# Vision tower on one core: router ranks in bf16, positions ahead of tile experts, gathers normalised by tile, slot weights in halves

## The chip, the cores and the metric

The kernel runs on one core of a Trainium2 chip. The metric is the device time of one execution in microseconds; the time quoted for a kernel is the median of several runs.

## What is computed

Two images of 128 x 128 are cut into 256 patches each; with a class token each image has 257 tokens of 192 channels. Two layers follow. The parts that the change touches, from the reference:

```python
def _L0_ffn_ref(x, Wr, W1, b1, W2, b2):       # 16 experts, 2 per token
    probs = jax.nn.softmax(jnp.einsum('bld,ed->ble', x, Wr), axis=-1)
    top_p, top_idx = jax.lax.top_k(probs, TOP_K)
    gating = jnp.sum(jax.nn.one_hot(top_idx, N_EXPERTS) * top_p[..., None], axis=-2)
    # for each expert e: y += gating_e * (gelu(x @ W1e + b1e) @ W2e + b2e)
    return x + y

h = h + _L0_ffn_ref(_layernorm(h), ...)
h = h + _L1_attn_ref(_layernorm(h), ...)      # 12 heads of 16, plain softmax
h = h + _L1_ffn_ref(_layernorm(h), ...)

def _L1_ffn_ref(x, slots, ...):               # 64 slots, a weight matrix pair each
    # tokens are mixed into 64 slot inputs per image: y
    y = jax.nn.gelu(jnp.einsum('sio,bsi->bso', fc1_weight, y) + fc1_bias, approximate=False)
    y = jnp.einsum('sio,bsi->bso', fc2_weight, y) + fc2_bias
    return jnp.einsum('bsd,bst->btd', y, combine_w)
```

`fc1_weight` and `fc2_weight` are 37.7 MB each in float32 and are read once.

## The kernel before

The program is written engine by engine; each engine runs its list in order, and semaphores (`then_inc`, `wait_ge`) tie the lists together. The 514 tokens lie in five tiles: four of 128 patches and one with the two class tokens. `h` is the residual, `xn` its normalised form, `xT` the transposed one. `link(ins)` on DVE makes the engine wait for that instruction before the next. `stay_busy(n, b)` puts n dummy bf16 matmuls of 512 columns into bank b; nobody reads them.

*Router.* After attention 0 and a normalisation, PE computes router logits; DVE forms softmax, the top two, their one-hot masks `oh` and the sum `ohs` (L1603), then the gates (L1605 to L1608). PE counts with matmuls over a strictly lower triangular matrix and over ones how many tokens of earlier rows and tiles chose each expert (the ranks). DVE makes from them the number of 128-row tiles per expert, the expert of each of the 23 tiles (`past`, `eidf`, `eid`, L1618 to L1621) and each token's row (`base`, `rank`, `prod`, `posf`, `posi`, L1623 to L1631). SP waits for `eid` before it loads the weights of the first two tiles; POOL waits for `posi` and scatters tokens to DRAM with ten indirect DMAs; SP waits for all ten, then loads tokens of four tiles and weights 2 and 3. On PE the gates are transposed (L821), multiplied with the expert biases and, after DVE has added that to `h` (L1636), 44 dummy matmuls follow, then `turn_tokens(0)` (L834).

*Experts.* A ring of four weight buffers; PE runs fc1(j+1), turn_tokens(j+2), fc2(j); SP stores output j and then loads weights and tokens j+4.

*Gather.* POOL waits for all stores and gathers with ten indirect DMAs (L592), two per token tile, on one semaphore. DVE waits for all ten, adds them to `h` in two rounds of five (L1668), raises `s_y`, and calls `normalise(2)`: statistics, aggregate, epsilon; ACT takes the root; DVE reciprocal and five normalisings; PE transposes tile by tile; ACT copies to `xT`; then the keys of attention 1 start. On ACT `deviations(2)` (the root, once) stands ahead of `copy_tiles(2)`. On PE `stay_busy(95, 2)` stands ahead of the transposes.

*Slot experts.* The buffer `arena` is a ring of 8 places, each for the matrices of a pair of slots (1152 KB), in two quads of four. Four rounds of fc1, then four of fc2. SP issues the first eight fc1 loads right after attention 0's projection (L459), the others when PE frees a quad (`s_free`). In fc2 (L508 to L514 on SP) one load brings both slots of a pair, PE waits for the whole quad and then does the even slots and the odd slots (24 matmuls each); DVE adds each into `Y2` under a mask. Five matmuls, the last adds and the store end the program.

In the profile a float32 matmul is shown as two passes.

## Time and profile before

| | us |
|---|---|
| three timed runs, median (lowest to highest) | 752.93 (752.54 to 757.40) |
| the profiled execution | 750.35 |
| its span, first to last instruction | 748.5 |
| PE busy | 556.7 (74%) |
| DVE busy | 309.9 (41%) |
| ACT busy | 223.4 (30%) |
| POOL busy | 123.8 (17%) |

Times within the trace count from the start of the span. Busy time includes the dummy matmuls. "Granted clock" (PEclk) is TensorE's clock as a share of 2.4 GHz; 0.50 is its lower level, 1.2 GHz; its mean over the span is 0.831. A time in brackets behind a row is the engine's idle time ahead of it, with what ended it.

### The profile page before, as it was taken

To read this page: it belongs to the slowest core of one execution; us is meant where nothing else is said; L and a number is where in the kernel's file an instruction comes from. 1 tells how busy PE (TensorE), PEld (TensorE's weight loads), DVE (VectorE), ACT (ScalarE), POOL (GpSimd) and SP (SyncE) were. 2 spreads that over 40 slices of the span, in tenths; PEclk is the share of its full clock that TensorE was granted. 3 is DMA by queue.
4 is the path that set the end of the run, shared out by engine and by line. 5 is a ranking of instruction groups with operands and counts; after the bars stand their busy time and mean duration, and the time that the engine had idled before them with its cause. 6 is when DMAs were issued, how large, how long until landed. Compare 5 with 4: busy or idle time off the path is not lost.

```text
span 748.5 us, 11071 instructions
## 1 busy us (share of the span) xinstructions
PE 556.7 (74%) x3881; PEld 399.3 (53%) x3881; DVE 309.9 (41%) x1100; ACT 223.4 (30%) x722; POOL 123.8 (17%) x157
## 2 busy tenths in 40 slices
PE   1969888657628887898988988989799355574564
PEld 1636654435417556898988646969544011242332
DVE  5289789998971530111111045756453000100001
ACT  0465465765743211433342112524140000000000
POOL 0051843686730031000000310000000000000000
PEclk9978786655657969999999989999788777868778
DMA  8400000001000697999898110000001999999992
GB/s 192 150 1 1 0 1 0 2 0 35 0 0 2 263 357 204 232 246 256 215 239 219 51 38 1 1 0 0 1 0 51 427 426 426 423 421 422 422 422 115
DMA packets 54523, 117.18 MB, mean 157 GB/s; under 512 B 7484, under 2 KB 36696, under 8 KB 50392
## 3 DMA queue, kind: packets, MB, share of 16 engines
q1 hardware_dynamic: 53592, 115.18, 44.7%
q0 software_dynamic: 896, 1.58, 0.7%
q8 instruction: 17, 0.28, 0.2%
q14 instruction: 18, 0.15, 0.1%
HBM read 111.04 MB, written 5.71 MB: 156 GB/s over the span
## 4 chain that ended last, share of the span: by engine, by line
PE 39%; DMA 24%; DVE 19%; ACT 5%; issue 5%; SPq 5%; POOL 3%; DVEq 0%; POOLq 0%; ACTq 0%
PE bank L599 35%; DMA arena<-in_fc 14%; DMA OT<-expert_rows 7%; ACT arena L1106 2%; DVE arena L1431 2%; DVE arena L1459 2%; DVE arena L1463 2%; PE bank L946 2%; POOL expert_rows L586 1%; POOL L L592 1%; DVE arena L1511 1%; DVE L L1697 1%; SPq L514 1%; DMA b1c<-in_b1e 1%; SPq L466 1%
## 5 line engine op out<-in xcount | busy, mean ns | idle before, releaser
L599 PE MATMUL bank<-arena,L 128*32 128x192 f32 x768 | 50.2, 442 | 36.2 <-DMA arena<-in_fc 36.2
L599 PE MATMUL bank<-arena,v 128*32 128x384 f32 x384 | 44.0, 624 | 35.6 <-DMA arena<-in_fc 35.6
L1242 ACT ACTIVATE OT<-bank,b1c 128x128 f32<-128x128 f32 x138 | 40.7, 365 | 98.8 <-PE bank L599 98.8
L599 PE MATMUL bank<-cstb 128*128 128x512 bf16 (+1 forms) x262 | 65.7, 412 | 1.6 <-DVE h L1636 1.6
L599 PEld LDWEIGHTS bank<-arena,L 128*32 128x32 f32 x768 | 31.4, 149 | 54.9 <-DMA arena<-in_fc 39.0
L599 PE MATMUL bank<-arena,qf 64*128 64x257 f32 (+1 forms) x144 | 39.9, 559 | 17.2 <-ACT qf L1060 9.6
L599 PEld LDWEIGHTS bank<-arena,v 128*32 128x32 f32 x384 | 14.2, 136 | 65.2 <-DMA arena<-in_fc 39.8
L599 PEld LDWEIGHTS bank<-cstb 128*128 128x128 bf16 (+1 forms) x262 | 26.8, 105 | 36.5 <-issue 9.1
L1641 DVE COPY OT<-bank 96x256 f32<-96x256 f32 x23 | 9.7, 421 | 86.2 <-PE bank L834 86.2
L599 PE MATMUL bank<-PT,v 128*64 128x128 f32 (+1 forms) x192 | 24.1, 396 | 27.4 <-ACT PT L1060 27.4
L599 PE MATMUL bank<-xT,wq 96*128 96x128 f32 (+5 forms) x224 | 40.7, 342 | 2.1 <-ACT vcb L1060 0.9
L1845 DVE SCALAR_TENSOR_TENSOR L<-bank,v,L 128x192 f32<-128x192 f32 x16 | 6.7, 418 | 80.9 <-PE bank L599 80.9
L599 PEld LDWEIGHTS bank<-xT,wq 96*128 96x128 f32 (+1 forms) x224 | 35.7, 216 | 7.7 <-issue 1.7
L599 PE MATMUL bank<-OT,v 96*128 96x128 f32 x288 | 34.3, 276 | 1.0 <-DVE OT L1641 1.0
L599 PEld LDWEIGHTS bank<-arena,qf 64*128 64x128 f32 (+1 forms) x144 | 22.0, 255 | 24.1 <-ACT qf L1060 10.4
L599 PEld LDWEIGHTS bank<-OT,v 96*128 96x128 f32 x288 | 33.6, 192 | 1.5 <-DVE OT L1641 1.5
L599 PEld LDWEIGHTS bank<-PT,v 128*64 128x64 f32 x192 | 15.5, 197 | 34.8 <-ACT PT L1060 31.4
L592 POOL DMA_INDIRECT L<-expert_out,posi x10 | 9.4, 940 | 138.8 <-DMA expert_out<-neg 136.1
L1263 ACT ACTIVATE neg<-bank,v 128x257 f32<-128x257 f32 x48 | 22.3, 472 | 32.8 <-DVE v L1704 32.8
L599 PE MATMUL bank<-OT,L 96*128 96x128 f32 x264 | 31.3, 275 | 0.0
L599 PEld LDWEIGHTS bank<-OT,L 96*128 96x128 f32 x264 | 30.9, 192 | 0.0
L1106 ACT ACTIVATE arena<-neg,arena 128x257 bf16<-128x257 f32 x52 | 25.7, 499 | 9.5 <-DVE arena L1427 6.8
(315 smaller groups left out, 1070.4 us busy)
## 6 DMA issues: line engine op xcount, KB each, us to landing
arena<-in_fc SPq DMA_DIRECT2D x64, 1152.0 KB, 11.4
v<-in_w1e SPq DMA_DIRECT2D x12, 576.0 KB, 5.0
w2e<-in_w2e SPq DMA_DIRECT2D x12, 576.0 KB, 5.9
L<-in_w1e SPq DMA_DIRECT2D x11, 576.0 KB, 4.8
neg<-in_w2e SPq DMA_DIRECT2D x11, 576.0 KB, 5.9
expert_rows<-hb SPq DMA_DIRECT2D x1, 2208.0 KB, 12.5
OT<-expert_rows SPq DMA_DIRECT2D x23, 96.0 KB, 5.3
expert_out<-neg SPq DMA_DIRECT2D x23, 96.0 KB, 2.2
```

What stands on the lines that cost most here:

```text
L466: e = sp.value_load(eid[0:1, j:j + 1] if isinstance(j, int) else eid[0:1, ds(j, 1)], min_val=0, max_val=E - 1)
L514: sp.dma_start(arena[:, n * SLOT:(n + 1) * SLOT].rearrange("p (s n) -> p s n", s=2), f2[ds(2 * (RING * i + n), 2)].rearrange("s p n -> p s ...
L592: nc.gpsimd.indirect_dma_start(yg[0:rows(t), t, k, :], None, ys, bass.IndirectOffsetOnAxis(posi[0:rows(t), k, t:t + 1], 0)).then_inc(s_gat ...
L599: return nc.tensor.matmul(o, l, r, start=start, stop=stop, **kw)
L946: i = nc.tensor.transpose(bank[:, 4 + u % 2, (hd % 2 * 2 + k) * P:(hd % 2 * 2 + k + 1) * P], PR1[:, hd, k * P:(k + 1) * P], ident)
L1106: i = nc.scalar.activation(signs[:, n, :], negs[t % 3][:, first + n, :], ACT.Sign, scale=-1.0, bias=thr[:, first + n:first + n + 1], accum ...
L1242: nc.scalar.activation(hT[n % 2][:, m, :], bank[:, 2 * (n % 2) + m // 3, (m % 3) * P:(m % 3 + 1) * P], ACT.Gelu, bias=b1c[:, n, m:m + 1]). ...
L1263: i = nc.scalar.activation(PR1[:, hd, :], bank[:, hd % 2 + 2 * (u % 2), 0:NT], ACT.Exp, bias=nmx1[:, u % 2, hd % 2:hd % 2 + 1], accum_out= ...
L1431: nc.vector.tensor_scalar(above[:, hd, :], neg_[:, hd, :], thr[:, hd:hd + 1], -AIM, ALU.is_gt, ALU.add, accum_out=exc[:, hd:hd + 1])
L1459: masked[hd] = mark(stt(W[:, hd % 4, :], neg_[:, hd, :], thr[:, hd:hd + 1], neg_[:, hd, :], ALU.is_gt, ALU.subtract, reverse1=True))
L1463: found[hd - 1] = mark(nc.vector.max(m8[:, hd - 1, :], W[:, (hd - 1) % 4, :]))
L1641: nc.vector.tensor_copy(xgT[n % 2], bank[0:KP, 4 + n % 2, 0:KD * P].rearrange("p (k n) -> p k n", k=KD)).then_inc(s_gx, 1)
```

## The change

Five things are edited.

1. `ohs` is bf16, and so are copies of the triangular matrix and of ones; the ranks take 7 matmuls in place of 20, the ones matmul for tile q writing all later tiles and the total at once. `stay_busy(14, 7)` ahead of them becomes `stay_busy(8, 7)`.
2. On DVE the positions are computed ahead of the tile experts, and the gates behind both.
3. Each token tile's gathers have a semaphore of their own; DVE adds, takes statistics, waits for ACT's root and normalises tile by tile. ACT takes root and copy in turn for each tile. `stay_busy(95, 2)` becomes `stay_busy(60, 2)`.
4. SP issues the first eight fc1 loads after `s_y`, behind four small loads.
5. An fc2 load brings one slot (576 KB); four even ones signal `s_half`, four odd ones `s_slot`. PE waits for each half by itself, with `stay_busy(6, 7)` between.

Besides, semaphores of three short chains between DVE and ACT are merged into one each, without an instruction more or less.

```diff
-        ohs = sb("ohs", [P, TILES, E])
+        ohs = sb("ohs", [P, TILES, E], BF16)
...
-            sp.wait_ge(s_prps, TILES)
-            for n in range(RING):
-                sp.dma_start(arena[:, n * SLOT:(n + 1) * SLOT], f1[n].rearrange("s p f -> (s p) f")).then_inc(s_slot[n // 4], 16)
...
             sp.dma_start(b2R, a["b2R"]).then_inc(s_sl, 16)
+            for n in range(RING):
+                sp.dma_start(arena[:, n * SLOT:(n + 1) * SLOT], f1[n].rearrange("s p f -> (s p) f")).then_inc(s_slot[n // 4], 16)
...
-                for n in range(RING):
-                    if n % 4 == 0:
-                        sp.wait_ge(s_free[n // 4], i + PAIRS // RING)
-                    sp.dma_start(arena[:, n * SLOT:(n + 1) * SLOT].rearrange("p (s n) -> p s n", s=2),
-                                 f2[ds(2 * (RING * i + n), 2)].rearrange("s p n -> p s n")).then_inc(s_slot[n // 4], 16)
+                for quad in range(RING // 4):
+                    sp.wait_ge(s_free[quad], i + PAIRS // RING)
+                    for odd, landed in enumerate((s_half, s_slot)):
+                        for n in range(4 * quad, 4 * quad + 4):
+                            at = n * SLOT + odd * MF * D
+                            sp.dma_start(arena[:, at:at + MF * D],
+                                         f2[ds(2 * (RING * i + n) + odd, 1)].rearrange("s p n -> p (s n)")
+                                         ).then_inc(landed[quad], 16)
...
-                                                 bass.IndirectOffsetOnAxis(posi[0:rows(t), k, t:t + 1], 0)).then_inc(s_gath, 16)
+                                                 bass.IndirectOffsetOnAxis(posi[0:rows(t), k, t:t + 1], 0)).then_inc(s_gath[t], 16)
...
-            stay_busy(14, 7)
+            stay_busy(8, 7)
             pe.wait_ge(s_msk, 1)
-            for t in range(TILES):
-                for q in range(t + 1):
-                    mm(bank[:, 5, t * E:(t + 1) * E], const("below" if q == t else "ones", rows(q)), ohs[0:rows(q), q, :],
-                       q == 0, q == t)
+            ranks = lambda lo, hi: bank[:, 5, lo * E:hi * E]
+            mm(ranks(0, 4), belowb[:, :], ohs[:, 0:4, :].rearrange("p t e -> p (t e)"), True, False, skip_group_check=True)
+            mm(ranks(4, 5), belowb[0:B, :], ohs[0:B, 4, :], False, False, skip_group_check=True)
             for q in range(TILES):
-                i = mm(bank[:, 5, TILES * E:(TILES + 1) * E], const("ones", rows(q)), ohs[0:rows(q), q, :], q == 0,
-                       q == TILES - 1)
+                later = TILES - q
+                i = mm(ranks(q + 1, TILES + 1).rearrange("p (t e) -> p t e", t=later), onesb[0:rows(q), :],
+                       ohs[0:rows(q), q, :].unsqueeze(1).to_broadcast([rows(q), later, E]),
+                       False, q == TILES - 1, skip_group_check=True)
             i.then_inc(s_rkps, 1)
...
-            stay_busy(95, 2)
+            stay_busy(60, 2)
...
-                    pe.wait_ge(s_slot[quad], 64 * g + 64 * (PAIRS // RING + 1))
                     for odd in range(2):
+                        if odd:
+                            pe.wait_ge(s_slot[quad], 64 * g + 64 * (PAIRS // RING + 1))
+                        else:
+                            pe.wait_ge(s_half[quad], 64 * g + 64)
...
                         i.then_inc(s_free[quad] if odd else s2_f2, 1)
+                        if not odd:
+                            stay_busy(6, 7)
...
-            deviations(2)
-            copy_tiles(2)
+            for t in range(TILES):
+                act.wait_ge(s_var, 3 + t)
+                nc.scalar.activation(sm[:, 1, t:t + 1], sm[:, 0, t:t + 1], ACT.Sqrt).then_inc(s_std, 1)
+                act.wait_ge(s_xtps, 2 * TILES + t + 1)
+                copy(xT[:, :, cols(t)],
+                     bank[0:KP, t, 0:KD * P].rearrange("p (k n) -> p k n", k=KD)[:, :, 0:rows(t)]).then_inc(s_xt, 1)
...
+            nc.vector.tensor_copy(belowb[:, :], const("below"))
+            nc.vector.tensor_copy(onesb[:, :], const("ones"))
...
-            dve.wait_ge(s_gath, 16 * TOPK * TILES)
-            for k in range(TOPK):
-                for t in range(TILES):
-                    i = stt(h[0:rows(t), t, :], yg[0:rows(t), t, k, :], top[0:rows(t), t, k:k + 1], h[0:rows(t), t, :],
-                            ALU.mult, ALU.add)
-                link(i)
-            dve.sem_inc(s_y, 1)
-
-            normalise(2)
+            for t in range(TILES):
+                dve.wait_ge(s_gath[t], 16 * TOPK)
+                for k in range(TOPK):
+                    link(stt(h[0:rows(t), t, :], yg[0:rows(t), t, k, :], top[0:rows(t), t, k:k + 1], h[0:rows(t), t, :],
+                             ALU.mult, ALU.add))
+                if t == TILES - 1:
+                    dve.sem_inc(s_y, 1)
+                link(nc.vector.bn_stats(stats[:, t, :], h[:, t, :]))
+                link(nc.vector.bn_aggr(mv[:, t, :], stats[:, t, :]))
+                ts(sm[:, 0, t:t + 1], mv[:, t, 1:2], EPS, None, ALU.add).then_inc(s_var, 1)
+                dve.wait_ge(s_std, 3 + t)
+                link(nc.vector.reciprocal(sm[:, 2, t:t + 1], sm[:, 1, t:t + 1]))
+                ts(xn[:, t, :], h[:, t, :], mv[:, t, 0:1], sm[:, 2, t:t + 1], ALU.subtract, ALU.mult).then_inc(s_xn, 1)
```

How the order on the engines moves is shown at three places, with the waits of each row in brackets. On DVE in the router, before, from the gates' last instruction to the sum into `h`:

```order
L1608 TENSOR_TENSOR gate<-gate 128x80 [waits vector_chain]
L1611 TENSOR_TENSOR filled<-bank,cst 128x80 [waits expert_ranks_in_psum]
...
L1618 TENSOR_TENSOR past<-ends,cst 1x368 [waits vector_chain]
L1620 TENSOR_REDUCE eidf<-past 1x23 [waits vector_chain]
L1621 TENSOR_SCALAR eid<-eidf 1x23 [waits vector_chain]
L1623 TENSOR_TENSOR base<-ends,ntile 128x16
...
L1631 CAST posi<-posf 128x10 [waits vector_chain]
L1633 TENSOR_TENSOR h<-h,xn 128x960
```

and in the changed kernel:

```order
L1623 TENSOR_TENSOR filled<-bank,cst 128x80 [waits expert_ranks_in_psum]
...
L1638 CAST posi<-posf 128x10 [waits vector_chain]
L1640 TENSOR_TENSOR past<-ends,cst 1x368
...
L1643 TENSOR_SCALAR eid<-eidf 1x23 [waits vector_chain]
L1646 TENSOR_SCALAR gate<-oh,top 128x16
...
L1649 TENSOR_TENSOR gate<-gate 128x80 [waits vector_chain]
L1651 TENSOR_TENSOR h<-h,xn 128x960
```

The positions have moved ahead of the tile experts, and the gates from before the wait for the ranks to behind both. On ACT, behind the last expert's GELU, before (the root of all five tiles, then five copies):

```order
L1064 ACT_TABLE_LOAD
L1064 ACTIVATE sm<-sm 128x5 [waits variances_ready]
L1060 ACTIVATE xT<-bank 96x2x128 [waits transposed_tiles_in_psum] x4
L1060 ACTIVATE xT<-bank 96x4 [waits transposed_tiles_in_psum]
L1060 ACTIVATE wq<-bank 96x514 [waits keys1_in_psum] x2
```

and in the changed kernel:

```order
L1263 ACT_TABLE_LOAD
L1263 ACTIVATE sm<-sm 128x1 [waits variances_ready]
L1072 ACTIVATE xT<-bank 96x2x128 [waits transposed_tiles_in_psum]
...
L1263 ACTIVATE sm<-sm 128x1 [waits variances_ready]
L1072 ACTIVATE xT<-bank 96x4 [waits transposed_tiles_in_psum]
L1072 ACTIVATE wq<-bank 96x514 [waits keys1_in_psum] x2
```

Root and copy now alternate, so that every root but the first stands behind a copy, which waits for PE. On PE, the first quad of a round of fc2, before:

```order
L599 MATMUL bank<-arena,L 32x192 [waits ring_quad_landed_0]
L599 MATMUL bank<-arena,L 32x192 x47
L599 MATMUL bank<-arena,L 32x192 [waits ring_quad_landed_1]
L599 MATMUL bank<-arena,L 32x192 x47
L1040 REGISTER_ALU
```

and in the changed kernel:

```order
L605 MATMUL bank<-arena,L 32x192 [waits ring_quad_even_slots_landed_0]
L605 MATMUL bank<-arena,L 32x192 x23
L605 MATMUL bank<-cstb 128x512 x6
L1052 REGISTER_ALU
L605 MATMUL bank<-arena,L 32x192 [waits ring_quad_landed_0]
L605 MATMUL bank<-arena,L 32x192 x23
```

Half of a quad's matmuls now wait for half of its loads, with six dummy matmuls between the halves.

## Rows read from the trace of the kernel before

**Rows 1.** The page: chain of work that ended last, by engine.

```profile
PE 39%; DMA 24%; DVE 19%; ACT 5%; issue 5%; SPq 5%; POOL 3%; DVEq 0%; POOLq 0%; ACTq 0%
```

**Rows 2.** Timeline, router stage: start us, us, engine, line, operation, out<-in, count.

```profile
260.77 6.60 PE L599 MATMUL bank<-ohs,cst 128*128 128x16 f32 x40 [2.32 <-DVE ohs L1603]
...
262.13 0.24 DVE L1608 TENSOR_TENSOR gate<-gate 128x80 f32<-128x80 f32 x1
...
267.41 0.24 DVE L1611 TENSOR_TENSOR filled<-bank,cst 128x80 f32<-128x80 f32 x1 [5.04 <-PE bank L599]
...
268.87 0.53 DVE L1618 TENSOR_TENSOR past<-ends,cst 1x368 f32<-1x368 f32 x1
...
270.08 0.15 DVE L1623 TENSOR_TENSOR base<-ends,ntile 128x16 f32<-128x16 f32 x1
...
271.32 0.17 DVE L1631 CAST posi<-posf 128x10 uint32<-128x10 f32 x1
...
274.36 11.02 PE L599 MATMUL bank<-cstb 128*128 128x512 bf16 x44 [1.57 <-DVE h L1636]
```

**Rows 3.** Timeline, first expert tiles, engine PE.

```profile
287.97 0.42 PE L834 MATMUL bank<-cst,OT 128*96 128x128 f32 x2 [2.58 <-DMA OT<-expert_rows]
...
295.71 0.42 PE L834 MATMUL bank<-cst,OT 128*96 128x128 f32 x2 [0.18 <-DMA b1c<-in_b1e]
```

**Rows 4.** Timeline from the last expert tile to the keys.

```profile
417.90 20.67 PE L599 MATMUL bank<-cstb 128*128 128x512 bf16 x95
...
421.01 1.00 POOL L592 DMA_INDIRECT L<-expert_out,posi  x1 [136.09 <-DMA expert_out<-neg]
...
432.28 0.87 POOL L592 DMA_INDIRECT L<-expert_out,posi  x1 [0.30 <-issue]
434.52 3.48 DVE L1668 SCALAR_TENSOR_TENSOR h<-L,top,h 128x192 f32<-128x192 f32 x10 [16.07 <-DMA L<-expert_out,posi]
...
439.59 0.44 DVE L1336 BATCH_NORM_AGGREGATE mv<-stats 128x2 f32<-128x6 f32 x5
...
440.74 1.54 DVE L1342 TENSOR_SCALAR xn<-h,mv,sm 128x192 f32<-128x192 f32 x5
...
443.74 2.85 PE L599 MATMUL bank<-xT,wq 96*96 96x257 f32 x6 [0.38 <-ACT xT L1060]
```

**Rows 5.** Groups by shape, 434 to 445 us: count | busy us, mean ns | idle.

```profile
L1668 DVE SCALAR_TENSOR_TENSOR h<-L,top,h 128x192 f32<-128x192 f32 x8 | 2.8, 414 | 16.1 <-DMA L<-expert_out,posi 16.1
```

**Rows 6.** Windows, slot weights, fc1 then fc2; last three: PEclk, DMA share, GB/s.

```profile
590.90:612.90 22.00, 11.38 (x97) 3.50 (x98) 0.56 (x1) 0.00 (x0) 0.00 (x0) 0.81 1.01 429
...
679.50:702.00 22.50, 11.30 (x196) 7.44 (x200) 1.84 (x5) 0.00 (x0) 0.00 (x0) 0.81 1.02 423
```

**Rows 7.** Timeline of two fc2 quads.

```profile
694.44 0.42 DVE L1845 SCALAR_TENSOR_TENSOR L<-bank,v,L 128x192 f32<-128x192 f32 x1 [8.45 <-PE bank L599]
696.39 0.42 DVE L1845 SCALAR_TENSOR_TENSOR L<-bank,v,L 128x192 f32<-128x192 f32 x1 [1.53 <-PE bank L599]
...
735.43 6.99 PE L599 MATMUL bank<-arena,L 128*32 128x192 f32 x96 [5.40 <-DMA arena<-in_fc]
739.66 0.42 DVE L1845 SCALAR_TENSOR_TENSOR L<-bank,v,L 128x192 f32<-128x192 f32 x1 [9.04 <-PE bank L599]
742.59 0.42 DVE L1845 SCALAR_TENSOR_TENSOR L<-bank,v,L 128x192 f32<-128x192 f32 x1 [2.52 <-PE bank L599]
```

**Rows 8.** Windows: behind the ranks, ahead of the keys, in the last quad.

```profile
264.00:267.40 3.40, 3.40 (x16) 3.25 (x16) 0.00 (x0) 0.00 (x0) 0.00 (x0) 0.50 1.01 426
...
441.10:443.70 2.60, 2.19 (x10) 1.64 (x10) 1.18 (x6) 1.59 (x5) 0.00 (x0) 0.50 0.44 168
...
739.00:741.00 2.00, 2.00 (x32) 1.26 (x28) 0.42 (x1) 0.00 (x0) 0.00 (x0) 0.50 0.00 0
```

**Rows 9.** Timeline, first fc1 group, engine PE.

```profile
572.05 7.92 PE L599 MATMUL bank<-arena,v 128*32 128x384 f32 x96
```

**Rows 10.** Chain of waits: the store of the last expert tile.

```profile
418.49 1.61 DMA expert_out<-neg
```

More of the change, by code:

```diff
@@ L182, in vit_tower @@
         failed = sb("failed", [1, 1], U32)
+        belowb = sb("belowb", [P, P], BF16)
+        onesb = sb("onesb", [P, P], BF16)
         bads = take(1, P)
@@ L380, in vit_tower @@
         s_yst = [sem(f"expert_out_stored_{n}") for n in range(NB)]
-        s_gath, s_y = sem("expert_out_gathered"), sem("experts_added")
+        s_gath = [sem(f"expert_out_gathered_{t}") for t in range(TILES)]
+        s_y = sem("experts_added")
         s_aw = sem("attn1_weights_landed")
@@ L398, in vit_tower @@
         s_slot = [sem(f"ring_quad_landed_{n}") for n in range(RING // 4)]
+        s_half = [sem(f"ring_quad_even_slots_landed_{n}") for n in range(RING // 4)]
         s_free = [sem(f"ring_quad_free_{n}") for n in range(RING // 4)]
@@ L996, in _ @@
             stay_busy(8, 0)
-            pe.wait_ge(s2_d, 1)
+            pe.wait_ge(s2_dm, 3)
             for t in range(4):
@@ L1296, in _ @@
             copy_tiles(3)
-            act.wait_ge(s2_mx, 1)
+            act.wait_ge(s2_dm, 1)
             for b in range(B):
@@ L1300, in _ @@
                                          accum_out=rs[0:S, b:b + 1])
-            i.then_inc(s2_exp, 1)
-            act.wait_ge(s2_csub, 1)
-            nc.scalar.activation(lgc, lgc, ACT.Exp).then_inc(s2_cexp, 1)
+            i.then_inc(s2_dm, 1)
+            act.wait_ge(s2_cm, 1)
+            nc.scalar.activation(lgc, lgc, ACT.Exp).then_inc(s2_cm, 1)
             act.wait_ge(s2_hb, 1)
@@ L1616, in _ @@
             link(nc.vector.tensor_reduce(ends[:, :], upto[:, :, :], AX.X, ALU.add))
-            link(tt(past[:, :, :], ends[0:1, :].unsqueeze(1).to_broadcast([1, MT, E]),
-                    const("tile", 1).unsqueeze(2).to_broadcast([1, MT, E]), ALU.is_le))
-            link(nc.vector.tensor_reduce(eidf[:, :], past[:, :, :], AX.X, ALU.add))
-            ts(eid[:, :], eidf[:, :], E - 1.0, None, ALU.min).then_inc(s_eid, 1)
             link(tt(base[:, :], ends[:, :], ntile[:, :], ALU.subtract))
@@ L1631, in _ @@
             nc.vector.tensor_copy(posi[:, :, :], posf[:, :, :]).then_inc(s_pos, 1)
+            link(tt(past[:, :, :], ends[0:1, :].unsqueeze(1).to_broadcast([1, MT, E]),
+                    const("tile", 1).unsqueeze(2).to_broadcast([1, MT, E]), ALU.is_le))
+            link(nc.vector.tensor_reduce(eidf[:, :], past[:, :, :], AX.X, ALU.add))
+            ts(eid[:, :], eidf[:, :], E - 1.0, None, ALU.min).then_inc(s_eid, 1)
+            for t in range(TILES):
+                ts(gate[:, t, :], oh[:, 0, t, :], top[:, t, 0:1], None, ALU.mult)
+                i = ts(gate2[:, t, :], oh[:, 1, t, :], top[:, t, 1:2], None, ALU.mult)
+            link(i)
+            tt(gate[:, :, :], gate[:, :, :], gate2[:, :, :], ALU.add).then_inc(s_gate, 1)
             link(tt(h[:, :, :], h[:, :, :], xn[:, :, :], ALU.add))
@@ L1664, in _ @@
             dve.wait_ge(s_scat, 16 * TOPK * TILES)
-            dve.wait_ge(s_gath, 16 * TOPK * TILES)
-            for k in range(TOPK):
-                for t in range(TILES):
-                    i = stt(h[0:rows(t), t, :], yg[0:rows(t), t, k, :], top[0:rows(t), t, k:k + 1], h[0:rows(t), t, :],
-                            ALU.mult, ALU.add)
-                link(i)
-            dve.sem_inc(s_y, 1)
-            normalise(2)
+            for t in range(TILES):
+                dve.wait_ge(s_gath[t], 16 * TOPK)
[10 more added lines that the diff above has]
+                ts(xn[:, t, :], h[:, t, :], mv[:, t, 0:1], sm[:, 2, t:t + 1], ALU.subtract, ALU.mult).then_inc(s_xn, 1)
+            dve.wait_ge(s_xn, 3 * TILES)
             dve.wait_ge(s_xt, 3 * TILES)
```

43 lines of the change are left out of this document (20 added, 23 removed).

## The prediction

> **What bounds the kernel now.** I read the chain of work that ended last first, by engine [rows 1]: PE holds 39% of it, DMA 24%, DVE 19%. No engine bounds the whole span; it is a run of stages in which engines hand small results to each other, and a last stage in which weights stream. So I priced the change stage by stage, in the timeline around the places it touches, and took the wait that ends last at each.
>
> *Router.* PE's 20 float32 rank matmuls (40 passes) run from 260.77 for 6.60 us; DVE waits for them and begins `filled` at 267.41 [rows 2]. From there DVE goes through the tile experts to the row positions, done at 271.32 + 0.17 = 271.49. POOL then scatters in ten steps, SP loads tokens, and PE, idle for 2.58 us, turns the first tile's tokens at 287.97 [rows 3]. Beside this runs a second path: gates, their transposes, the gated bias, the sum into `h`, then 44 dummy matmuls from 274.36 for 11.02 us, to 285.38 [rows 2]. The scatter path ends last, by 2.6 us only.
>
> *Gather.* After the last expert tile PE runs 95 dummy matmuls from 417.90 for 20.67 us, to 438.57. POOL starts its ten gathers at 421.01, the last at 432.28; only when this has landed does DVE start, at 434.52, and then sums, normalises, PE transposes, ACT copies, and the keys begin at 443.74 [rows 4].
>
> *Slot experts.* DMA moves 429 GB/s in the fc1 stretch and 423 in the fc2 stretch with a busy share of 1.01 to 1.02 [rows 6]. PE needs at most 6.99 us for a quad of four pairs [rows 7], whose loads take 11.2, and waits for the next. What is not hidden is what follows the last landing: PE starts at 735.43, DVE's last sum at 742.59, 7.16 us later, the first half of it at the lower clock, 0.50 [rows 7, 8].
>
> **The change, part by part.**
>
> *Ranks and positions.* The ranks become 7 bf16 matmuls, which this trace lacks. From below, 48 float32 passes of 32 rows took 1.95 us at full clock (694.44 to 696.39, [rows 7]), 0.04 each, so 0.3 for seven; from above seven at the mean of the old ones (6.60/40 = 0.165), 1.2. The old ones have the same 128 rows to load, part of them at half clock; I take 0.8, nearer to them. `filled` starts at about 261.6 in place of 267.4. The gates no longer sit before it, which costs nothing there. Positions also pass the tile experts (268.87 to 270.08, 1.2 us), so the chain from `filled` to positions falls from 4.08 to 2.87 us. Positions are ready near 264.5: 7.0 us earlier (6.4 to 7.1).
>
> That gain is not all passed on. DVE now does the tile experts (1.3 us) and then the gates after the positions; the gates took 1.7, from beside the first rank matmul to 262.13 + 0.24. So gates at 267.4 to 267.5; before, they were early, but PE's transposes of them came behind the ranks, at 267.37. Gated bias, sums and the 44 dummy matmuls, which stay, then end at 285.5, as before, since PE has idled and I keep its clock at the 0.50 it has there now [rows 8]. The tokens have landed at 281.0. What is late next is PE itself: it reaches the first turn at 285.5 in place of 287.97. 2.45 us, and 0.18 us more because PE's wait before the first expert output, 0.18 in [rows 3], ends too: weights 2 and 3 are issued 7 us earlier. **2.6 us.** Expert tiles then follow at the old pace, as each pair's weights are loaded only when a pair is done. SP also no longer has the eight slot loads ahead of the expert weights; the tokens, not the weights, were what the first tile waited for, so this is worth nothing. Moved behind `s_y`, they take eight times 2.8 us of DMA from 438 on and are wanted at 572 [rows 9]; the second attention, which issues no load in between, hides them.
>
> *Gathers by tile.* Two gathers make a tile, 2.5 us apart per tile, and the last lands at 434.5. One tile costs DVE: two sums that wait for each other, 0.414 each [rows 5] and 0.03 between; statistics, no longer than a sum, 0.4; from the aggregate to the normalising 439.59 to 440.74, less four aggregates of 0.08, 0.85 (ACT's root is in it); and 0.29 until the next tile's first sum can follow the normalising (1.54 less one of 0.37, by four). 2.4 us, from [rows 4]. It just keeps up with the gathers. But the order on ACT is root, copy, root, copy, and the copy of tile 0 waits for PE's transposes, which stand behind the 60 dummy matmuls: 417.90 + 60 x 0.2176 = 430.95. So tile 1's root can start only at 431.8 (0.85 taken for transposes and copy), while DVE has waited for it since 428.6. From there DVE runs 2.4 us a tile: tile 2 starts at 432.55, tile 3 at 434.95, tile 4 at 437.35; tile 4 is normalised at 439.4 + 0.4, transposed and copied, and the keys start at 440.5. **3.2 us** (2.4 to 4.0 for 0.2 us more or less per tile). Without that hold it would be 6.0. The 35 dummy matmuls dropped cost nothing by themselves: PE is at clock 0.50 ahead of the keys today too [rows 8].
>
> *Slot halves.* Bytes and packet length (4608 bytes) stay; a quad is now 8 loads of 576 KB, even slots first. The last even half lands 5.6 us before the last odd one. PE works it off then, and after the last landing does only the odd half. At full clock 48 passes take 1.95 us (694.44 to 696.39), at half clock 4.23 (735.43 to 739.66) [rows 7]. The new six dummy matmuls follow the even half: from -5.6, at half clock 4.2 us, to -1.4, then six of 0.21 to 0.43 us: they end between 0.1 us before and 1.2 after the landing, and the clock is up by then: the quad whose first half ended at 694.44 did the second half at full clock, and in the last quad the second half took 2.93 us, of which some 1.8 were still at half clock (1.8/4.23 + 1.1/1.95 = 1), so it rose near 741.5, 6 us after PE's start. I take a slip of 0.5, the odd half at full clock, and 0.15 of handover: 0.5 + 1.95 + 0.15 = 2.6 in place of 7.16. **4.6 us.**
>
> Against it stands the price of 32 more loads. From below nothing. From above: in fc2 each load has twice the packets of fc1 at half the length, and the rate is 423 in place of 429 GB/s [rows 6], for a quad of 4.72 MB 11.16 in place of 11.00 us, 0.16; the same again for twice as many loads is 1.3 us over eight quads. I take 0.3, near the lower end, because the packets, which set the rate, do not change. SP now issues eight per quad; a quad is free some 4 us sooner after its landing than before, and a whole other quad (11.2 us) is in flight meanwhile, so the issues stay hidden.
>
> The Trainium skill speaks against this part: "DMA: Bandwidth & Descriptors", section "Anatomy of one DMA — SWDGE (gpsimd) path", gives each DMA a fixed cost of about 2.0 us whatever its size, which, were it unhidden, would be an estimated 64 us for 32 loads. By that rule this part would lose; the trace here shows quads following each other at full rate, so the fixed part is overlapped with the loads behind it.
>
> *The merged semaphores* remove no instruction of work: nothing.
>
> **Sum.** 2.6 + 3.2 + 4.6 - 0.3 = 10.1 us. The profiled execution took 750.35 us (span 748.5); it would take 740.25. The three timed runs have a median of 752.93, 2.6 us above it, so I forecast 752.93 - 10.1 = **742.8 us**.
>
> **Rivals.**
> 1. *The tail stays cold.* Clock 0.50 through the last quad: even half to -1.4, six dummies at 0.43 to +1.2, odd half 4.23: 5.6 us after the landing, the gain there is 1.5 and not 4.6. For it: in the last quad of [rows 7] the clock rose only after 6 us. Against: in the quad before 694.44 it was up within its first half. 745.9 us.
> 2. *The gather pipeline isn't held by ACT*, or catches up faster than 2.4 us a tile: 6.0 in place of 3.2, 740.0 us. Against: ACT's program order.
> 3. *The router keeps the full clock*, so that the path of gated bias from 267.4 to 274.36 sheds 2 us and the 44 dummies take 9.4: PE is free at 282, and 3.5 us more of the scatter gain arrives: 739.3 us. Against: in [rows 8] the clock is already down behind the ranks, and now PE idles longer.
> 4. *Slower: the fixed part of a load shows.* Nearest row: a 96 KB store lands 1.6 us after its issue [rows 10], of which its bytes at 422 GB/s are 0.2; so up to 1.4 us per added load, 32 x 1.4 = 45 us: 788 us. It decides from (10.1 + 0.3)/32 = 0.33 us per load on. Against: [rows 6], where successive loads leave no gap.
>
> **How the numbers follow.** About 1% (7.5 us) is what a measurement of this kernel can tell from no change: faster means below 745.4, slower above 760.5. Forecast 0.60, rival 1 0.16, rival 2 0.11, rival 3 0.07, rival 4 0.06. Faster: nearly all of the forecast (0.57) and rivals 2 and 3: 0.75. Same: rival 1 and the forecast's upper edge (1.3 us for loads, 4.0 against 2.4 in the gather): 0.19. Slower: rival 4, 0.06. The range runs from below rivals 2 and 3 (738) to rival 1 with the dearer loads (745.9 + 1.0, rounded up to 747.5).
>
> **What would show it.** Positions about 7 us earlier, but the first turn only 2.5 us earlier and right behind the 44 dummy matmuls, without the wait for DMA. DVE waiting for ACT in tile 1 of the gather until the 60 dummies end, and the keys 3.2 us nearer to the last expert tile. 11.0 to 11.2 us from quad to quad, still at 420 GB/s, and under 3 us from PE's first pass on the last odd half to the last sum. I am wrong if the quads stretch beyond 11.3 us, if PE's clock shows 0.50 in the last odd half, or if the eight slot loads show up as a wait at the first fc1 quad.

## The result and the profile after

| us | before | changed |
|---|---|---|
| timed runs, median (lowest to highest), four each | 753.48 (752.54 to 757.40) | 744.19 (743.60 to 746.29) |
| the profiled execution | 750.35 | 746.29 |
| its span | 748.5 | 744.4 |
| mean granted clock over the span | 0.831 | 0.833 |

The ratio of the times is 0.9886, with a 95% interval of 0.9844 to 0.9927. The medians differ by 9.3 us. Ratios leave out executions that ran over 1.5% above their kernel's fastest, and need not equal the quotient of two medians. The two profiles differ by only 4.1 us, since the one of before (750.35) is below all four timed runs and the one of the changed kernel is the highest of its four. So I cut both spans at the same instructions (DVE's `ohs`; its first write of an expert output, `neg`; the last such write; PE's first matmul for the keys; SP's first slot load that waits for PE; PE's start on the last landed matrices; the last sum) and compare piece by piece; "repeat" is the same changed kernel profiled again.

| from - to, us | before | changed | repeat |
|---|---|---|---|
| start - `ohs` (attention 0, router logits) | 260.47 | 264.72 | 265.02 |
| `ohs` - first expert output (router) | 37.69 | 35.81 | 34.52 |
| first expert output - last expert output | 119.94 | 119.73 | 119.90 |
| last expert output - keys (gather) | 25.64 | 22.37 | 22.37 |
| keys - first slot load that waits for PE (attention 1) | 132.58 | 134.34 | 132.37 |
| first such load - last matrices landed (slot stream) | 159.11 | 159.22 | 159.07 |
| last matrices landed - last sum (tail) | 7.16 | 2.32 | 2.32 |
| last sum - end | 5.91 | 5.89 | 5.93 |

In the first pair, the three edited pieces give 1.88 + 3.27 + 4.84 = 9.99 us, and the others take 5.9 us back, 4.25 of it ahead of `ohs`. Those 4.25 don't come from the edits: among the experiments below, b2_halves_only has the code of before up to `ohs` and reached it at 265.69 us, and b1_whole_pairs has the changed code there and reached it at 260.51.

*Router.* Timeline of the changed kernel (start us, us, engine, line, operation; in brackets the idle time ahead), answering to [rows 2] and [rows 3]:

```profile
265.02 0.31 PE L605 MATMUL bank<-ohs,belowb 128*128 128x64 bf16 x2 [1.93 <-DVE ohs L1621]
265.26 0.39 PE L605 MATMUL bank<-ohs,onesb 128*128 128x80 bf16 x5
...
265.69 0.24 DVE L1623 TENSOR_TENSOR filled<-bank,cst 128x80 f32<-128x80 f32 x1 [0.73 <-PE bank L605]
...
268.41 0.17 DVE L1638 CAST posi<-posf 128x10 uint32<-128x10 f32 x1
...
271.49 1.12 PE L828 MATMUL bank<-cst,gate 128*16 128x128 f32 x5 [5.83 <-DVE gate L1649]
...
278.95 12.02 PE L605 MATMUL bank<-cstb 128*128 128x512 bf16 x43 [1.97 <-DVE h L1654]
290.80 0.38 PE L841 MATMUL bank<-cst,OT 128*96 128x128 f32 x2
```

`posi` is done 3.86 us after `ohs` begins, against 11.02 before: 7.16 us earlier. The first turn comes with no wait, right behind the dummies. But the dummies take longer here than the 11.02 us of before: 12.0 us for the 43 that the trace has, and some 12.4 with the missing one, since the idle time ahead of them is 0.4 us more than the 1.57 of the other profiles. Windows of the same profile (us, busy of PE, PEld, DVE, ACT, POOL, then granted clock, DMA share, GB/s), the first half of the dummies and the rest:

```profile
279.00:285.00 6.00, 6.00 (x17) 2.17 (x17) 0.00 (x0) 0.00 (x0) 2.44 (x3) 0.57 0.62 197
285.00:291.00 6.00, 6.00 (x30) 2.77 (x28) 0.00 (x0) 0.00 (x0) 0.00 (x0) 1.00 0.84 224
```

PE now stands still for 5.83 us while DVE does positions, tile experts and gates. The first 6 us of the dummies had the clock at 0.77 in the kernel before and at 0.78 in the repeat of the changed kernel, in this order:

```profile
274.40:280.40 6.00, 6.00 (x22) 2.44 (x23) 0.00 (x0) 0.00 (x0) 4.48 (x6) 0.77 1.04 279
279.00:285.00 6.00, 6.00 (x22) 2.50 (x23) 0.00 (x0) 0.00 (x0) 2.70 (x3) 0.78 0.66 199
```

The pause of 5.83 us is the same in all eight profiles with this router code, and the 44 dummies took 10.96 to 11.13 us in five of them and 12.4 to 12.6 in three. So the pause by itself doesn't make them longer; what does is open.

*Gather.* Timeline, answering to [rows 4]: DVE ends tile 0, does tile 1 and begins tiles 2, 3 and 4; ACT's copy and root stand between.

```profile
420.27 12.90 PE L605 MATMUL bank<-cstb 128*128 128x512 bf16 x58
...
431.53 0.15 DVE L1692 TENSOR_SCALAR sm<-mv 128x1 f32<-128x1 f32 x1
...
433.01 0.38 PE L616 MATMUL bank<-cst,xn 128*96 128x128 f32 x2
...
433.43 0.38 ACT L1072 ACTIVATE xT<-bank 96x256 f32<-96x256 f32 x1 [4.27 <-PE bank L616]
433.71 0.19 ACT L1263 ACTIVATE sm<-sm 128x1 f32<-128x1 f32 x1
433.93 0.16 DVE L1694 RECIPROCAL sm<-sm 128x1 f32<-128x1 f32 x1 [2.24 <-ACT sm L1263]
...
434.42 0.88 DVE L1686 SCALAR_TENSOR_TENSOR h<-L,top,h 128x192 f32<-128x192 f32 x2
...
436.87 0.86 DVE L1686 SCALAR_TENSOR_TENSOR h<-L,top,h 128x192 f32<-128x192 f32 x2
...
439.30 0.84 DVE L1686 SCALAR_TENSOR_TENSOR h<-L,top,h 2x192 f32<-2x192 f32 x2
...
442.63 3.71 PE L605 MATMUL bank<-xT,wq 96*96 96x257 f32 x8 [0.35 <-ACT xT L1072]
```

This is the hold that the prediction described: DVE has tile 1's variance at 431.68 and gets the root at 433.9, because ACT's copy of tile 0 stands ahead of it and waits for a transpose behind the 60 dummies. After it, a tile takes 2.45 and 2.43 us.

*Tail.* Timeline of the last quad, answering to [rows 7]:

```profile
730.61 3.46 PE L605 MATMUL bank<-arena,L 128*32 128x192 f32 x48 [3.45 <-DMA arena<-in_fc]
...
734.41 1.39 PE L605 MATMUL bank<-cstb 128*128 128x512 bf16 x5 [0.33 <-issue]
...
736.19 2.16 PE L605 MATMUL bank<-arena,L 128*32 128x192 f32 x48 [0.39 <-DMA arena<-in_fc]
738.51 0.42 DVE L1868 SCALAR_TENSOR_TENSOR L<-bank,v,L 128x192 f32<-128x192 f32 x1 [3.87 <-PE bank L605]
```

Even half at the lower clock, dummies done 0.39 us before the landing, odd half in 2.16 us; from PE's first pass on it to the last sum 2.32 us. The windows below show fc1 and fc2, answering to [rows 6], and the even half and the odd half, answering to [rows 8]; the stream kept its rate.

```profile
590.90:612.90 22.00, 12.04 (x103) 3.83 (x99) 0.56 (x1) 0.00 (x0) 0.00 (x0) 0.81 1.01 429
679.50:702.00 22.50, 13.97 (x202) 8.26 (x204) 1.84 (x5) 0.00 (x0) 0.00 (x0) 0.85 1.02 422
731.00:734.00 3.00, 3.00 (x44) 1.73 (x36) 0.00 (x0) 0.00 (x0) 0.00 (x0) 0.55 1.02 421
...
736.20:738.40 2.20, 2.15 (x48) 1.45 (x48) 0.00 (x0) 0.00 (x0) 0.00 (x0) 1.00 0.00 0
```

### The profile page after: what moved, and what is told of

It reads as the page before. It is cut to its first block, busy times and chain, and to the rows that moved or that the text cites. A ratio compares the mean times of both kernels' runs of the same rounds, so it can differ in the third digit from the quotient of the medians.

```text
span 744.4 us, 11114 instructions
## 1 busy us (share of the span) xinstructions
PE 552.0 (74%) x3836; PEld 393.9 (53%) x3855; DVE 313.7 (42%) x1110; ACT 224.2 (30%) x726; POOL 123.9 (17%) x157
## 4 chain that ended last, share of the span: by engine, by line
PE 41%; DMA 23%; DVE 21%; SPq 5%; issue 5%; ACT 5%; DVEq 0%; POOL 0%; ACTq 0%; POOLq 0%
PE bank L605 37%; DMA arena<-in_fc 14%; DMA OT<-expert_rows 7%; DVE arena L1447 3%; DVE arena L1475 2%; SPq L519 2%; ACT arena L1118 2%; DVE arena L1479 2%; PE bank L953 2%; DVE arena L1527 1%; DVE L L1720 1%; DVE arena L1466 1%; SPq L467 1%; PE bank L841 1%; ACT arena L1072 1%
## 5 line engine op out<-in xcount | busy, mean ns | idle before, releaser
L605 PE MATMUL bank<-arena,L 128*32 128x192 f32 x768 | 42.2, 379 | 28.6 <-DMA arena<-in_fc 27.4
L605 PE MATMUL bank<-arena,qf 64*128 64x257 f32 (+1 forms) x144 | 42.7, 596 | 15.5 <-ACT qf L1072 9.6
L605 PEld LDWEIGHTS bank<-arena,L 128*32 128x32 f32 x768 | 27.0, 125 | 43.7 <-DMA arena<-in_fc 33.4
L605 PE MATMUL bank<-xT,wq 96*128 96x128 f32 (+5 forms) x224 | 43.3, 357 | 2.1 <-ACT vcb L1072 0.9
L605 PEld LDWEIGHTS bank<-xT,wq 96*128 96x128 f32 (+1 forms) x224 | 37.5, 225 | 8.5 <-issue 1.7
## 6 DMA issues: line engine op xcount, KB each, us to landing
arena<-in_fc SPq DMA_DIRECT2D x32, 1152.0 KB, 11.7
expert_rows<-hb SPq DMA_DIRECT2D x1, 2208.0 KB, 12.6
```

The lines of the kernel that those rows point to most:

```text
L605: return nc.tensor.matmul(o, l, r, start=start, stop=stop, **kw)
```

## The experiments

Ratios are to the kernel before, with 95% intervals; the kernel before was timed beside each. Edits are to the changed kernel unless said otherwise. Stage times come from one profile each and show causes that the whole time, with intervals of some 2 to 7 us to either side, can't.

**The changed kernel again** (a1_repeat).

> The changed kernel once more, unedited. My account of the first pair of profiles is that the edited stages gave 10.1 us (router with experts 2.1, gather 3.3, tail 4.8, stream -0.1) and that 6.0 us were lost in stages without an edit, where TensorE's clock lay otherwise (4.25 ahead of the expert choices, 1.75 between the keys of attention 1 and the first fc1 load of the ring). If that loss is chance, the repeat comes out at 9 to 11 us under the kernel before, and the time up to the expert choices varies between profiles of the same code. If the edits cause it (rival: moved loads or fewer dummy matmuls ahead of it), the repeat shows the same 4.25 and 1.75 us again.

745.09 us (nine runs, 743.34 to 749.22), ratio 0.9909 (0.9878 to 0.9939). The stages are the last column of the table above: tail, stream and gather are the same to 0.15 us; the router and attention 1 are not. By the medians it is 8.0 us below the kernel before, less than the 9 to 11 that were expected if the loss in the unedited stages was chance, and in its profile the span up to `ohs` is long again. The router differs by the dummies, which here took as long as before:

```profile
278.99 10.99 PE L605 MATMUL bank<-cstb 128*128 128x512 bf16 x44 [1.57 <-DVE h L1654]
```

**The tail: whole pairs back** (b1_whole_pairs), and **halves alone, on the kernel before** (b2_halves_only).

```diff
@@ b1_whole_pairs, SP
-                for quad in range(RING // 4):
-                    sp.wait_ge(s_free[quad], i + PAIRS // RING)
-                    for odd, landed in enumerate((s_half, s_slot)):
...
+                    sp.dma_start(arena[:, n * SLOT:(n + 1) * SLOT].rearrange("p (s n) -> p s n", s=2),
+                                 f2[ds(2 * (RING * i + n), 2)].rearrange("s p n -> p s n")).then_inc(s_slot[n // 4], 16)
@@ b1_whole_pairs, PE
-                        if not odd:
-                            stay_busy(6, 7)
```

> The changed kernel with fc2 loads of whole pairs and without the dummies between the halves (the other edits stay). Theory: only the tail changes, 2.3 us from the last landing to the last sum back to 5.7 to 7.2; from the first fc1 load of the ring to the last landing 159.1 us as with halves, so an added load costs nothing. Rival: halved loads cost 0.16 us a quad, then 157.8 us here.

> The kernel before with only the fc2 loads halved and the six dummies between the halves. Theory: 4.8 us less than before, all of it behind the last landing (7.16 to 2.3 us); router (28.0 us from ohs to the first turn), gather (25.6 us) and the stage from the keys to the first fc1 load (132.6 us in the one profile so far) as before. If that last stage comes out at 134 us or so here too, where neither the loads nor the gather are edited, its 1.75 us in the changed kernel were chance.

b1_whole_pairs: 750.98 us, ratio 0.9937 (0.9903 to 0.9970). b2_halves_only: 751.87 us, ratio 0.9942 (0.9900 to 0.9985), so 4.4 us by itself. The last quad of b1_whole_pairs, timeline and windows:

```profile
732.37 6.84 PE L602 MATMUL bank<-arena,L 128*32 128x192 f32 x96 [5.55 <-DMA arena<-in_fc]
...
739.37 0.42 DVE L1860 SCALAR_TENSOR_TENSOR L<-bank,v,L 128x192 f32<-128x192 f32 x1 [2.36 <-PE bank L602]
```

```profile
732.00:738.00 6.00, 5.63 (x72) 3.48 (x76) 0.42 (x1) 0.00 (x0) 0.00 (x0) 0.50 0.00 0
738.00:740.00 2.00, 1.36 (x33) 0.76 (x23) 0.42 (x1) 0.00 (x0) 0.00 (x0) 1.00 0.00 0
```

The tail is 7.00 us again, 4.68 more than in the changed kernel; b2_halves_only has 2.31. By the ratios, the tail part alone (b2_halves_only) gives 0.6% and the rest of the change without it (b1_whole_pairs) 0.6%, together 1.2%, where the whole change gives 1.1%. The stream takes 158.92 and (before) 159.11 us without the 32 added loads and, in eleven profiles, 159.07 to 159.32 with them: at most 0.4 us, 0.013 per load. The twelfth, b2_halves_only, took 160.5. Its last five quads took 55.9 us, against 55.8 before and 56.0 in the changed kernel, so the loads aren't slower there; what it lost, it lost in one stretch of 8 us:

```profile
666.00:670.00 4.00, 4.00 (x58) 2.20 (x60) 0.31 (x1) 0.00 (x0) 0.00 (x0) 0.82 1.02 421
670.00:678.00 8.00, 5.55 (x106) 3.33 (x98) 1.43 (x4) 0.00 (x0) 0.00 (x0) 0.98 0.96 330
```

In this profile PE did the first even half and the six dummies at the lower clock, in 4.07 and 2.27 us, and freed the first quad so late that SP issued its next loads at 670.3 us, 2.6 us before those in flight had landed; that was 4.0 us in the kernel before and 5.2 in the changed one. So the issues were not always hidden. That the late issue caused the drop in the rate is likely, but not shown by a run. The Trainium skill, "DMA: Bandwidth & Descriptors", section "Anatomy of one DMA — SWDGE (gpsimd) path", puts a fixed part of about 2.0 us on each DMA, for DMAs issued from GpSimd; the loads here are issued from SP. The estimate of 64 us that the prediction weighed is not in these traces: at most 0.4 us came in eleven profiles. The section "Rules for kernel authors" of the same page of the Trainium skill advises to issue a DMA early, so that its fixed cost overlaps, and the traces agree with that: at 4.0 and 5.2 us ahead the rate held, at 2.6 it did not.

**No dummies between the halves** (a5_no_dummies).

```diff
-                        if not odd:
-                            stay_busy(6, 7)
```

> The changed kernel without the six dummy matmuls between the halves of a quad. Theory: they keep the clock up for the last odd half; without them that half runs partly at 0.50, so last landing to last sum takes 2.5 to 4.5 us in place of 2.3. Rival: the clock stays up by itself across a gap of a few us, 2.3 us remain. The stream of loads takes 159 us either way.

748.17 us, ratio 0.9882 (0.9842 to 0.9922). Last halves and the output matmuls, timeline; and the windows of the same:

```profile
741.64 4.07 PE L605 MATMUL bank<-arena,L 128*32 128x192 f32 x48 [3.43 <-DMA arena<-in_fc]
746.33 3.66 PE L605 MATMUL bank<-L,v 128*128 128x192 f32 x10 [0.63 <-DVE L L1866]
```

```profile
741.60:745.80 4.20, 4.07 (x48) 2.17 (x48) 0.00 (x0) 0.00 (x0) 0.00 (x0) 0.50 0.00 0
746.00:750.00 4.00, 3.66 (x10) 2.50 (x10) 1.71 (x5) 0.00 (x0) 0.00 (x0) 0.50 0.00 0
```

Tail 4.22 and end 7.64 in place of 2.31 and 5.93: here the six dummies are worth 3.6 us, half of it in the output matmuls behind, and splitting alone gives 7.0 - 4.2 = 2.8. But this is one profile of a long execution (755.3 us, mean clock 0.815, where the median is 748.17), and the whole time doesn't separate this kernel from the changed one. The other profiles hold more, as no dummies stand between an odd half and the next even one. In the eleven with halves and dummies, 51 halves began after 3.3 to 3.6 us of waiting: 7 took 2.16 us, 11 took 4.06 or 4.07, and their mean is 3.45. 51 others began within 0.9 us of PE's last work, and all took 2.16. So for the last half the dummies are worth 0 to 1.9 us, 1.3 on the mean, and a5_no_dummies shows the dear end of it; what they are worth in the output matmuls is shown once, 1.7 us.

**ACT's order in the gather** (a4_roots_first), **fewer dummies there** (a3_gather42) and **the gather part undone** (e1_gather_undone: sums over all tiles, one root, 95 dummies).

```diff
@@ a4_roots_first, ACT
                 nc.scalar.activation(sm[:, 1, t:t + 1], sm[:, 0, t:t + 1], ACT.Sqrt).then_inc(s_std, 1)
+            for t in range(TILES):
                 act.wait_ge(s_xtps, 2 * TILES + t + 1)
@@ a3_gather42, PE
-            stay_busy(60, 2)
+            stay_busy(42, 2)
```

> The changed kernel with ACT's five roots all ahead of its five copies; 60 dummy matmuls stay. If the order on ACT is what holds DVE, its wait of 2.2 us before the reciprocal of tile 1 goes and tile 4 is normalised 2.4 us sooner, although PE is as late as before; the copies then come in a row behind the last root, 0.27 us each, the last of them hidden by PE's transposes. Keys 2.0 to 2.4 us sooner than in the changed kernel. If it was PE (the transposes) and not ACT's order, nothing changes.

> The changed kernel with 42 dummy matmuls in place of 60 behind the last expert tile. Theory: ACT's copy of tile 0, which waits for the transposes behind the dummies, holds the root of tile 1 by 2.2 us; with 42 they end at about 429.4 (18 x 0.218 = 3.9 us sooner) and DVE runs at the pace of the gathers. Keys 2.2 to 2.6 us sooner, time 2 us less. Rival: DVE's own 2.4 us per tile bounds it (nothing gained), or the clock drops ahead of the keys for longer (0.5 to 1 us lost again).

> The changed kernel with the gather part undone: one round of sums over all tiles, one root, 95 dummy matmuls. From the last expert output to the keys 25.6 us in place of 22.37, so 3.2 us more there. If the gather part is what sets off the extra stretch at the lower clock in attention 1 (rival: its 60 dummies leave PE idle for longer ahead of the keys), keys to first fc1 issue falls back to 132.6 us and the gather part is worth about 1.5 us net; if it is the router part or chance, that stage stays between 133.8 and 135.6 and the time is 3.2 us above the changed kernel's.

Last expert output to the keys: 20.38 (a4_roots_first), 20.42 (a3_gather42), 24.85 (e1_gather_undone), against 22.37. Times 743.93, 740.58 and 747.81; ratios 0.9864 (0.9805 to 0.9924), 0.9816 (0.9763 to 0.9869) and 0.9901 (0.9870 to 0.9931). Tile 1 in a4_roots_first, whose PE still has its 60 dummies:

```profile
430.14 0.15 DVE L1693 TENSOR_SCALAR sm<-mv 128x1 f32<-128x1 f32 x1
430.56 0.16 DVE L1695 RECIPROCAL sm<-sm 128x1 f32<-128x1 f32 x1 [0.27 <-ACT sm L1263]
...
431.06 0.86 DVE L1687 SCALAR_TENSOR_TENSOR h<-L,top,h 128x192 f32<-128x192 f32 x2
...
433.48 0.87 DVE L1687 SCALAR_TENSOR_TENSOR h<-L,top,h 128x192 f32<-128x192 f32 x2
```

The wait of 2.24 us is 0.27. Nothing but two loops in place of one changed, so ACT's order was the hold, and taking the dummies away does the same from the other side. What bounds now is DVE, 2.43 us a tile. In e1_gather_undone the gather part shows as worth 2.5 us, less than the 3.27 against the kernel before: from DVE's first sum to the keys the same code took 8.58 us there and 9.22 before, and PE's transposes in it 1.48 and 2.19. So some 0.7 of the 3.27 is how fast the transposes ran and not the new order. Its attention 1 took 135.06 us, so the gather part isn't what lengthens that.

**Fewer dummies behind the gated bias** (a2_dummies24), and **gates ahead of the positions** (c2_gates_first: the block of gates moved up behind `ohs`, 44 dummies kept).

```diff
@@ a2_dummies24, PE
-            stay_busy(44, 6)
+            stay_busy(24, 6)
```

> The changed kernel with 24 dummy matmuls in place of 44 ahead of the first expert tile. Theory: in the changed kernel PE reaches the first turn of tokens at 290.8 and the tokens, issued at 283.3, lie there since about 285.3, so 5.5 us of the scatter gain are hidden by the dummies. 24 of them end 20 x 0.213 = 4.3 us sooner: 4 us faster than the changed kernel, DMA or the last dummy ending the wait. Rival: the dummies are needed for the clock; then fc1(0) and fc1(1) run at 0.50 (2.9 us each more) and the gain is 0 to 1 us.

> The changed kernel with the gates put back ahead of the wait for the ranks; the tile experts stay behind the positions. Theory: the gates moved behind the positions are what keeps the path gates, bias, dummies at its old length (from the expert choices ohs to the first turn of tokens 25.2 us in the repeat, 28.0 before). With gates first the ranks wait 1 us for DVE (positions 4.8 us after ohs in place of 3.9), but the sum into h ends some 9 us after ohs in place of 13.9, the 44 dummies at about 20, and the tokens bound the first turn: about 22 us after ohs, 3 us sooner than the repeat. Rival: the bias path is as long with gates first, since the sums wait for DVE anyway: 25 us and nothing gained.

a2_dummies24: 740.41 us, ratio 0.9811 (0.9750 to 0.9871); `ohs` to the first expert output 31.5 us, 3.0 less than the repeat. The 24 dummies took 8.07 us, longer each, yet the first expert tile ran at full clock all the same:

```profile
280.12 8.07 PE L605 MATMUL bank<-cstb 128*128 128x512 bf16 x24 [1.57 <-DVE h L1654]
288.03 0.38 PE L841 MATMUL bank<-cst,OT 128*96 128x128 f32 x2
288.93 2.95 PE L605 MATMUL bank<-OT,v 96*128 96x128 f32 x24 [0.51 <-DVE OT L1659]
```

c2_gates_first: 745.96 us, ratio 0.9821 (0.9734 to 0.9908). The first turn came 22.2 us after `ohs`, 2.6 sooner than in the repeat, but the first output 38.1 us after it, 3.6 later. Timeline of PE, and windows over the dummies, the gap, and twice behind it:

```profile
270.73 11.68 PE L605 MATMUL bank<-cstb 128*128 128x512 bf16 x44 [1.57 <-DVE h L1654]
284.33 0.42 PE L841 MATMUL bank<-cst,OT 128*96 128x128 f32 x2 [1.92 <-DMA OT<-expert_rows]
285.26 5.49 PE L605 MATMUL bank<-OT,v 96*128 96x128 f32 x24 [0.51 <-DVE OT L1659]
```

```profile
275.00:282.00 7.00, 7.00 (x34) 3.15 (x33) 0.00 (x0) 0.00 (x0) 4.08 (x5) 1.00 0.81 243
282.00:285.00 3.00, 0.84 (x4) 0.17 (x2) 0.21 (x1) 0.00 (x0) 0.00 (x0) 1.00 0.44 110
285.00:290.00 5.00, 4.74 (x22) 4.74 (x23) 0.21 (x1) 0.88 (x3) 0.00 (x0) 0.51 0.84 220
290.00:295.00 5.00, 4.49 (x21) 4.05 (x21) 0.42 (x1) 1.22 (x5) 0.00 (x0) 0.50 1.06 259
```

With the gates early, the tokens are late again, PE waits 1.92 us for them, and behind the wait PE runs some 14 us at the lower clock. The earlier start lost more than it won in this profile.

**The eight slot loads back at their old place** (b3_slots_early).

> The changed kernel with the eight first slot loads back at their old place, behind the projection of attention 0. Question: why attention 1, from the keys to the first fc1 issue, takes 133.8 to 135.6 us in most runs of the changed kind and 132.6 in the kernel before, though its code is the same. Theory A (it is the clock: PE sits at 0.50 for an extra stretch between 480 and 500 us, set off by when the stages before it ran, and not by the loads): the stage stays above 133.5 us here too, the eight loads are worth nothing, and the whole takes within 1 us of the changed kernel's time. Rival B (the eight loads, which run beside the stage from 442 to 470 us in the changed kernel, hold it up): 132.6 us here, and the router stage, whose expert weights queue behind them again, no slower than the changed kernel's by more than 0.3 us.

742.78 us, ratio 0.9834 (0.9750 to 0.9918). Attention 1 took 130.16 us, less than in any other profile, and the router stage 36.1. Rival B asked for 132.6 and theory A for above 133.5; neither came. What the runs say together: with the loads late the stage took 130.5 to 135.6, with them early 130.2 here and 132.6 twice, in the kernel before and in b2_halves_only. The place of the loads isn't told apart from chance, and isn't needed for any of it.

**Combinations**: c3_best (gates first with 54 dummies, roots first, eight dummies behind the transposes of each of four tiles) and f1_two_edits (24 dummies and roots first, nothing else).

> The changed kernel with four edits: gates ahead of the positions on DVE with 54 dummy matmuls in place of 44, so that PE has no gap before the first turn; the five roots of the gather ahead of the five copies on ACT; eight dummy matmuls behind the transposes of each of the first four tiles there, so that PE does not stand still ahead of the keys. Expected from a1_repeat's stages: ohs to first expert output 34.5 - 2.5 = 32 us if the clock stays up (c2_gates_first lost 6 us of it: 38); last expert output to the keys 20.4 in place of 22.4 us; the keys of attention 1 run at full clock, so keys to scores 12.5 to 13.5 in place of 15.2 us, in which case that stage as a whole is 130 to 133 us. Together 6 to 7 us below the changed kernel, about 738. Rival: the dummies do not bring the clock up, or bring it down again later in attention 1: then only the 2.0 of the roots and at most 2.5 of the router remain, 740 to 742.

> The changed kernel with the two edits that gave most for least: 24 dummy matmuls in place of 44 behind the gated bias, and the five roots of the gather ahead of the five copies on ACT, with the 60 dummies kept. Expected: from ohs to the first expert output 31.6 us, as a2_dummies24 showed (35.81 in the changed kernel's profile, 34.5 in its repeat), with the first expert tile still at full clock; last expert output to the keys 20.4 in place of 22.37; tail as in the changed kernel. The untouched stages (23 expert tiles 117 to 122 us, attention 1 130 to 136 us from keys to the first fc1 issue) move by themselves. Sum 2.9 + 2.0 = 4.9 us against the changed kernel's repeat, 740 us, and a ratio to the kernel before of 0.982. Rival: the earlier starts are taken back by the clock in the stages behind, as in c2_gates_first; then it is no faster than the changed kernel, 743 to 745.

c3_best: 741.98 us, ratio 0.9818 (0.9728 to 0.9909). Its dummies did hold the clock at the keys, whose stretch had 0.50 before:

```profile
440.00:443.00 3.00, 3.00 (x15) 2.24 (x14) 0.08 (x1) 0.59 (x1) 0.00 (x0) 1.00 0.72 239
```

keys to the first scores 13.3 us, against 15.2 in the repeat, but the gather took 21.4 in place of 20.4, so 0.9 net; the router 33.1, 1.4 less than the repeat. About 738 was expected and 741.98 came, within what the rival there said; its interval doesn't part it from the changed kernel. f1_two_edits: **739.70 us, ratio 0.9781 (0.9724 to 0.9839)**, the fastest by its median, and its interval lies clear of the changed kernel's (from 0.9844) and of the repeat's (from 0.9878), but not of a2_dummies24's and a3_gather42's. Router 31.6 and gather 20.41, as expected; attention 1 took 135.4 in its profile. It is the version to keep.

## Why the forecast held, and where its steps were off

The forecast was 742.8 us, the range 738.0 to 747.5; 744.19 came. Step by step:

- *Positions 7.0 us earlier*: 7.16. The seven rank matmuls were taken at 0.8; `ohs` to `filled` is 0.97 with its handovers.
- *Router 2.6*: the mechanism held (first turn right behind the dummies, no wait). The size moved: "the 44 dummy matmuls, which stay, then end at 285.5, as before" was right in the repeat, 24.96 us after `ohs` and 24.91 before, and wrong in the first profile, 26.25, where they ran longer at the lower clock. The 0.18 for the wait between first turn and first expert output was too small: 0.46 in both. The term is 1.88 in the first profile and 3.17 in the repeat. Over all eight profiles with this router code the stage is 34.5 to 34.7 five times and 35.8 to 36.1 three times, a mean of 35.1, 2.6 below [rows 2]'s kernel. That the mean hits is luck in part, as before has only two profiles (37.7 and 39.5).
- *Gather 3.2*: 3.27, with the hold, its place and 2.4 us a tile as worked out; shown by a4_roots_first. Some 0.7 of it is luck: with the gather part undone the stage was only 2.5 us longer. "Without that hold it would be 6.0" was too high: 5.26, since DVE at 2.43 us a tile ends later than the last gather lands.
- *Tail 4.6*: 4.84. The handover was priced well, the odd half took 2.16 and not 1.95, and the slip of 0.5 was none: the even half took 3.46 and not 4.2, so that the dummies ended 0.39 us before the landing.
- *32 more loads, -0.3*: between nothing and 0.4, but 1.4 in b2_halves_only. That "the issues stay hidden" failed there.
- *Eight first loads moved, semaphores merged, nothing*: nothing that these runs tell.

Sum of the edited pieces with the stream: 9.88 in the first pair, 11.3 in the repeat, and 10.1 forecast. The median moved by 9.3 in the first measurement and by 8.0 in the repeat, so the stages that the sum left out took 0.6 to 3.3 us back. That they took so little when the result was measured is luck. One of them may be a price that the forecast lacks: attention 1 took 132.6 us in both profiles with the code of before, and 130.2 to 135.6, on the mean 133.9, in the twelve others. Two profiles are too few to tell these 1.3 us from chance.

Rivals: 1 (cold tail) fell with 2.16 us for the last odd half in all eleven profiles with the six dummies, though a5_no_dummies shows that it is real without them; 2 (no hold by ACT) fell; 3 (full clock in the router) did not come: the dummies took some 12.4 us in the first profile and 10.99 in the repeat, against the 9.4 of this rival; 4 (fixed part of a load) fell in b1_whole_pairs.

What stays open: why attention 1 takes 130.2 to 135.6 and the span up to `ohs` 260.5 to 266.8 us. In the first profile of the changed kernel a stretch of attention 1 ran at the lower clock that ran at full clock before; these are its windows, and then those of the kernel before:

```profile
488.00:492.00 4.00, 3.78 (x19) 2.88 (x20) 1.75 (x5) 0.00 (x0) 0.00 (x0) 0.62 0.02 4
492.00:496.00 4.00, 4.00 (x17) 2.88 (x16) 0.00 (x0) 0.38 (x1) 0.00 (x0) 0.53 0.00 0
```

```profile
488.00:492.00 4.00, 4.00 (x29) 3.00 (x29) 1.75 (x5) 0.00 (x0) 0.00 (x0) 1.00 0.00 0
492.00:496.00 4.00, 4.00 (x29) 2.83 (x28) 1.80 (x4) 0.38 (x1) 0.00 (x0) 1.00 0.00 0
```

The stretch that holds these windows (458 to 494 us before) took 39.05 us there and 35.73 before. In the repeat of the changed kernel it took 35.73 too, so the edits don't force it; what sets it off wasn't found, and neither the loads nor the gather part could be shown to do it.
